# Adding the two parts of the attention heads on VectorE before TensorE transposes them

**Profiler page.** The page is one execution under the profiler, slowest core; times in us unless marked ns, Lnnn a source line. Parts: engine busy times, 40 slices in busy tenths (PEclk is TensorE's granted clock), DMA queues, the critical chain, the costliest instruction groups (busy, mean ns, idle before and its releaser), DMA issues.

```text
span 869.7 us, 15410 instructions; the slowest of 8 cores (865.8 to 869.7 us)
## 1 busy us (share of the span) xinstructions
PE 741.4 (85%) x4599; PEld 371.2 (43%) x4674; DVE 479.0 (55%) x1314; ACT 439.3 (51%) x850; POOL 107.5 (12%) x164
## 2 busy tenths in 40 slices
PE   0746888989999999999687888689999999999994
PEld 0733444545555555554333333234444444444442
DVE  3337868787788779999777776874500210000010
ACT  1132256868788877776766888565033100233000
POOL 7021000001000000000112333223120001000010
PEclk9999899999999999999888999999999999999997
DMA  8999997359999994101526999988999213100113
GB/s 162 175 161 168 239 236 180 100 146 211 172 167 142 138 136 120 49 26 38 157 67 109 180 229 215 197 191 177 217 181 166 63 25 49 24 1 1 25 25 48
DMA packets 43187, 111.19 MB, mean 128 GB/s; under 512 B 5857, under 2 KB 6113, under 8 KB 43106
## 3 DMA queue, kind: packets, MB, share of 16 engines
q0 software_dynamic: 26784, 65.28, 49.0%
q1 hardware_dynamic: 16322, 44.92, 18.1%
HBM read 104.14 MB, written 52.43 MB: 180 GB/s over the span
## 4 chain that ended last, share of the span: by engine, by line
PE 63%; DVE 11%; issue 10%; ACT 7%; DMA 7%; POOL 1%; DVEq 1%; ACTq 0%; another core or an unknown queue 0%; POOLq 0%; SPq 0%
PE pX L1480 6%; PE pCR L1480 6%; PE pVA L1292 6%; PE pVB L1294 6%; PE pX L1336 5%; PE pCR L1336 5%; DMA WVb<-WV 5%; PE pVB L1496 3%; PE pCB L1496 3%; PE pCA L1495 3%; PE pVA L1495 3%; ACT ob L567 3%; PE pX L1415 2%; PE pVB L1429 1%; PE pVA L1428 1%
## 5 line engine op out<-in xcount | busy, mean ns | idle before, releaser
L1294 PE MATMUL pVB<-WVb,hT 128*128 128x512 bf16 x256 | 100.1, 391 | 0.5 <-issue 0.3
L1292 PE MATMUL pVA<-WVb,hT 128*128 128x512 bf16 x252 | 98.6, 391 | 1.7 <-DVE big L1071 1.6
L1229 DVE TENSOR_TENSOR h<-pVA,Rb 128x512 f32<-128x512 f32 x4 | 2.8, 691 | 108.6 <-PE pVB L1498 108.6
L1336 PE MATMUL pX<-OWb,ob 128*128 128x512 bf16 x256 | 60.6, 380 | 1.1 <-ACT ob L567 1.0
L1480 PE MATMUL pX<-OWb,x 128*128 128x512 bf16 x253 | 60.3, 379 | 0.2
L1336 PE MATMUL pCR<-OWb,ob 128*128 128x512 bf16 x255 | 60.3, 379 | 0.1
L1480 PE MATMUL pCR<-OWb,x 128*128 128x512 bf16 x249 | 59.8, 379 | 0.4
L708 ACT ACTIVATE WVb<-pX,hcol 128x512 bf16<-128x512 f32 x16 | 11.0, 687 | 90.1 <-PE pX L1480 90.1
L567 ACT ACTIVATE ob<-pX,bvF 128x128 bf16<-128x128 f32 x128 | 36.5, 367 | 30.7 <-PE pX L1320 30.7
L404 POOL TENSOR_SCALAR n2g<-n2c 128x1 f32<-128x1 f32 x32 | 7.1, 223 | 297.2 <-ACT big L582 203.5
L523 ACT ACTIVATE hbf<-x,nb,rs 128x1024 bf16<-128x1024 f32 x32 | 39.7, 1239 | 3.9 <-DVE nb L924 3.7
(11 more groups left out here) (352 smaller groups left out, 1806.1 us busy)
## 6 DMA issues: line engine op xcount, KB each, us to landing
x<-x_in SPq DMA_DIRECT2D x32, 512.0 KB, 12.4
y<-x SPq DMA_DIRECT2D x32, 512.0 KB, 14.5
x<-wmod POOLq DMA_DIRECT2D x24, 512.0 KB, 49.1
y<-x POOLq DMA_DIRECT2D x24, 512.0 KB, 7.3
d_hw<-hw POOLq DMA_DIRECT2D x4, 2048.0 KB, 89.9
x<-d_hw POOLq DMA_DIRECT2D x4, 2048.0 KB, 15.0
x<-hw POOLq DMA_DIRECT2D x4, 2048.0 KB, 38.8
d_h<-ob SPq DMA_DIRECT2D x20, 256.0 KB, 3.7
```

The costliest lines, as they stand in the source:

```text
L1292: e.matmul(T["pVA"], T["hT"][:, j * 128:(j + 1) * 128], T["WVb"][:, j * 1024: j * 1024 + 512], start=(j == 0), stop=(j == 7))
L1294: m = e.matmul(T["pVB"], T["hT"][:, j * 128:(j + 1) * 128], T["WVb"][:, j * 1024 + 512: (j + 1) * 1024], start=(j == 0), stop=(j == 7))
L1336: m = e.matmul(T[bank], T["outT"][:, j * 128:(j + 1) * 128], T["OWb"][:, j * 1024 + half * 512: j * 1024 + half * 512 + 512], start=(j == ...
```

**Timings so far.**

- median of 3 runs: 872.18 us (871.26 to 875.44)
- span of the profiled execution, slowest core: 869.7 us
- spans of the 8 cores: 865.8 to 869.7 us
- PE / DVE / ACT busy, of the span: 741.4 / 479.0 / 439.3 us
- attention rounds: about 60 to 415 us of the span
- granted TensorE clock, core shown: 0.971 of full speed, 1.00 from 101 to 404 us

**Computes.**

```python
values = jnp.einsum('bnw,hwa->bhna', x, value_weight)
cross, diag, extra = (cexp(cross), cexp(diag), cexp(extra))
num = jnp.cumsum(cross * values, axis=2) * p2e * extra + values * diag
den = jnp.cumsum(cross, axis=2) * p2e * extra + diag
out = num / den
return jnp.einsum('bhna,hwa->bnw', out, output_weight)
...
x = x + ga * attn(layernorm(x) * (1 + ca) + sa)
x = x + gb * ffn(layernorm(x) * (1 + cb) + sb)   # light on all, heavy on 1024 routed tokens
```

**Modification.** VectorE gets a third operation per round, `both_parts`: it adds `t2` to `t1` in place, both bf16 in SBUF. `heads_turn` waits for that sum and multiplies only it, 8 products a round in the place of 16. The waits that protect `t1` and `t2` from being overwritten move accordingly. Besides, eight pairs of semaphores are merged under new names with raised counts (`wq0` and `hw1_0` become `wq_hw1_0`, and so on).

```diff
     def own_part(c):
         if c > 0:
-            e.wait_ge(S["ot_b"], c)
+            e.wait_ge(S["tsum"], c)
         e.wait_ge(S["ab"], c + 1)
...
     def past_part(c):
+        if c > 0:
+            e.wait_ge(S["ot_b"], c)
         e.wait_ge(S["cum"], c + 1)
...
+    def both_parts(c):
+        e.wait_ge(S["t2"], c + 1)
+        e.wait_ge(S["t1"], c + 1)
+        e.tensor_tensor(T["t1"], T["t1"], T["t2"], ALU.add).then_inc(S["tsum"], 1)
...
         own_part(c)
         past_part(c)
+        both_parts(c)
...
     def heads_turn(c):
-        e.wait_ge(S["t2"], c + 1)
-        e.wait_ge(S["t1"], c + 1)
+        e.wait_ge(S["tsum"], c + 1)
...
-                e.matmul(T[bank][:, b * 128:(b + 1) * 128], T["t1"][:, at: at + 128], T["idb"], start=True, stop=False)
-                m = e.matmul(T[bank][:, b * 128:(b + 1) * 128], T["t2"][:, at: at + 128], T["idb"],
-                             start=False, stop=True)
+                m = e.matmul(T[bank][:, b * 128:(b + 1) * 128], T["t1"][:, at: at + 128], T["idb"],
+                             start=True, stop=True)
```

More of the change, by code:

```diff
@@ L51 @@
 SEMS = (
[2 rows of a table removed]
+    "consts_sp", "consts_pool", "cvec", "wq_hw1_0", "wq_hw1_1", "wq_hw1_2", "wq_hw1_3",
+    "wv0", "wv1", "wv2", "wv3", "k123", "ow_hw2_0", "ow_hw2_1", "ow_hw2_2", "ow_hw2_3", "wga", "wcb", "wsb", "wgb", "rt_lg",
     "lb2", "hb2", "lw1", "lw2", "rl0", "rl1", "rl2", "rl3", "jsh", "usq",
[1 row of a table removed]
+    "goff",
     "hg0", "hg1", "hg2", "hg3", "ya0", "ya1", "ya2", "ya3", "y0", "y1", "y2", "y3",
@@ L61 @@
     "ln_mv", "bn", "ln_sum", "ln_mu", "ln_sq", "ln_rs", "ln_nb", "hn", "hn_tp", "hTe", "kproj", "vals", "kk_c", "kk_d", "cr", "dw",
-    "dens", "den_read", "den_s", "ab", "cv", "cum", "t2", "t1", "car", "ot_a", "ot_b", "oTe", "o_a", "o_b", "xh_a", "xh_b",
+    "dens", "den_read", "den_s", "ab", "cv", "cum", "t2", "t1", "tsum", "car", "ot_a", "ot_b", "oTe", "o_a", "o_b", "xh_a", "xh_b",
     "mean2", "sq2", "s1", "rs2", "p2clip",
@@ L281, in sp_program @@
         load_x(c)
-    e.wait_ge(S["ow1"], 16)
+    e.wait_ge(S["ow_hw2_1"], 16)
     load_x(4)
-    e.wait_ge(S["ow2"], 16)
+    e.wait_ge(S["ow_hw2_2"], 16)
     load_x(5)
-    e.wait_ge(S["ow3"], 16)
+    e.wait_ge(S["ow_hw2_3"], 16)
     for c in range(6, 11):
@@ L365, in pool_program @@
     for s8 in range(8):
-        e.dma_start(T["wq"][s8], T["wmod"][s8 * 128:(s8 + 1) * 128, 0:2048]).then_inc(S[f"wq{s8 // 2}"], 16)
+        e.dma_start(T["wq"][s8], T["wmod"][s8 * 128:(s8 + 1) * 128, 0:2048]).then_inc(S[f"wq_hw1_{s8 // 2}"], 16)
     e.dma_start(T["idb"], T["c_id"]).then_inc(S["consts_pool"], 16)
@@ L385, in pool_program @@
         e.dma_start(T["OWb"][:, k * 2048:(k + 1) * 2048].rearrange("p (s o) -> p s o", s=2),
-                    T["OW"][k * 256:(k + 1) * 256, :].rearrange("(s p) o -> p s o", p=128)).then_inc(S[f"ow{k}"], 16)
+                    T["OW"][k * 256:(k + 1) * 256, :].rearrange("(s p) o -> p s o", p=128)).then_inc(S[f"ow_hw2_{k}"], 16)
     e.wait_ge(S["modf_mm"], 1)
@@ L438, in pool_program @@
                 e.dma_start(T["v_hw1b"][:, p * 8192:(p + 1) * 8192].rearrange("p (s o) -> p s o", s=8),
-                            T["d_hw1"].rearrange("(s p) o -> p s o", p=128)[:, :, p * 1024:(p + 1) * 1024]).then_inc(S[f"hw1_{p}"], 16)
+                            T["d_hw1"].rearrange("(s p) o -> p s o", p=128)[:, :, p * 1024:(p + 1) * 1024]).then_inc(S[f"wq_hw1_{p}"], 16)
     add_row(NACC - 1)
@@ L457, in pool_program @@
         e.dma_start(T["v_hw2b"][:, p * 8192:(p + 1) * 8192].rearrange("p (s o) -> p s o", s=8),
-                    T["hw2"][p * 1024:(p + 1) * 1024, :].rearrange("(s p) o -> p s o", p=128)).then_inc(S[f"hw2_{p}"], 16)
+                    T["hw2"][p * 1024:(p + 1) * 1024, :].rearrange("(s p) o -> p s o", p=128)).then_inc(S[f"ow_hw2_{p}"], 16)
     for n in range(4, NG):
@@ L967, in out_fold @@
             w = T["OWb"][:, s * 1024:(s + 1) * 1024]
-            e.wait_ge(S[f"ow{s // 2}"], 16)
+            e.wait_ge(S[f"ow_hw2_{s // 2}"], 16)
             e.scalar_tensor_tensor(w, w, 2.0, T["v_GAb"], ALU.mult, ALU.mult).then_inc(S["folded"], 1)
@@ L1241, in pe_program @@
         if s8 % 2 == 0:
-            e.wait_ge(S[f"wq{s8 // 2}"], 32)
+            e.wait_ge(S[f"wq_hw1_{s8 // 2}"], 32)
         for b in range(16):
@@ L1476, in heavy_w1 @@
         if j == 0 and b % 8 == 0:
-            e.wait_ge(S[f"hw1_{b // 8}"], 16)
+            e.wait_ge(S[f"wq_hw1_{b // 8}"], 48)
         for s in range(8):
@@ L1492, in heavy_w2 @@
             if n == 0 and b % 8 == 0:
-                e.wait_ge(S[f"hw2_{b // 8}"], 16)
+                e.wait_ge(S[f"ow_hw2_{b // 8}"], 32)
             lhs = T["gTh"][b][:, t * 128:(t + 1) * 128]
```

**Estimate beforehand.** VectorE, TensorE and ScalarE pace the 32 attention rounds by turns, TensorE 94% busy in regular rounds, VectorE nearly gapless in late ones. Losses of 5, 0.6 and 2.5 us were summed as 872.2 + 8, about 880.5 us, range 875.5 to 887.

**After the run.** Change in run time: +1.3%.

The changed kernel takes 884.87 us (median; 883.93 to 885.87), the kernel before 872.45 us in the same comparison. By these medians it is 12.4 us slower. The ratio is 1.0134, with a 95% interval of 1.0115 to 1.0153, which is 11.7 us. The profiled execution spans 882.8 us on its slowest core, against 869.7 us.

What follows compares the result with a forecast made beforehand.

Steps and rivals of the forecast that it cites:

- the eight late rounds: Attention rounds from 340 us, VectorE busy 10.57 of 11 us: the sum lengthens each by 0.6 us, 5 us in all.
- the last turn of heads: End of the attention rounds: the sum adds 0.6 us once more before this turn.
- the rounds between 160 and 198 us: VectorE's tail leads straight into the gates there; four or five such rounds give another 2.5 us.
- The saved products are worth nothing: Heads' turn on TensorE: eight products fewer, 0.44 us a round, bring nothing; TensorE only waits longer before the cumulative products.
- The rival: Regular rounds: if ScalarE's evacuation paces them, starting 0.22 us earlier wins in some 20 rounds, about 869 us; no separate chance.
- The sum hides in the regular rounds: Regular rounds, 10.11 us apart: the sum falls into VectorE's idle time around the gates and costs nothing.
- The price of the sum: VectorE behind the past part: a bf16 sum of 1024 elements, estimated at 0.6 us between rows of 497 and 1205 ns.
- Nothing later gives it back: After the attention rounds, which end near 415 us: no later stage was seen that would give the loss back.

**Why the prediction was right in direction, and where its terms were off.**

The change made the kernel 12.4 us slower (872.45 to 884.87 us, ratio 1.0134, interval 1.0115 to 1.0153). The forecast was 880.5 us, 8 us slower, with a range of 875.5 to 887 us that held the result. Its terms were 5 us for the eight late rounds (they begin near 329 us, not at 340 as it says), 0.6 us for the last turn of heads and 2.5 us for the rounds between 160 and 198 us, 8.1 us in all, which makes 880.3; measured, these made 6.6, 0.8 and 2.4 us, and some 3 us fell where the forecast had nothing.

The main cause is VectorE's time for the added sum, in rounds where VectorE has no gap to take it. In rounds 23 to 30 VectorE was already busy without a break but for 0.24 us a round, and each round grew by about 0.8 us; the eight together went from 84.57 to 91.21 us, 6.6 of the 12.4 us. Rounds 7 to 9, in which VectorE also makes modulation rows, grew by another 2.4 us, and round 0 by 0.8. With the sum left out and everything else of the change in place (the own part is then missing from the output), the same stretches take 84.43, 36.36 and 7.70 us, as before, and the kernel 873.63 us beside 870.71 us for the kernel before in those runs. With the sum kept in rounds 10 to 21 alone, the kernel takes 871.39 us, no difference.

**The saved products are worth nothing: right.** The prediction said that TensorE would only wait longer for the weighted values, which stand next in its queue. With 8 products and no sum rounds 10 to 22 take 131.49 us, to the hundredth what they took with 16, and TensorE's wait ahead of the cumulative products grew by 0.45 us a round, the time of the eight products. With 16 products put back beside the sum, rounds 23 to 30 take 91.17 us against 91.21. The rival, that ScalarE's copies of the turned heads would start earlier and win this in some 20 rounds, for 869 us, falls with this.

**The sum hides in the regular rounds: right but for 0.7 us.** The forecast put it at nothing in rounds 10 to 22, where VectorE has idle time. Eleven of these 13 rounds kept their 10.11 us. Two, rounds 13 and 20, took 0.35 to 0.38 us more, by a stall of VectorE whose cause stays open (below). With the sum in rounds 10 to 21 alone, rounds 10 to 22 take 131.52 us against 131.49.

**The price of the sum, 0.6 us: too small, and this is the term that failed.** The operation itself was well estimated: 0.69 us long, with the next one 0.61 us after its start. The Trainium skill, in "VectorE: DVE Perf Modes", section "Rules for kernel authors", gives an operation on two tensors twice the rate when both are bf16 and lie in SBUF; the trace agrees, 693 ns for the sum against 1205 ns for a product of the same size with one float32 source. What was missed is where the sum stands. It reads what the operation directly ahead of it writes, so it starts 0.79 us after that one, where independent neighbours start 0.60 us apart. Moved behind two operations that do not feed it, it cost 0.61 us: rounds 23 to 30 fell from 91.21 to 89.59 us, 0.20 us each. Eight late rounds at 0.79 us make 6.3 us, and one stall more among them adds 0.35 us; measured, they grew by 6.6 us, and the forecast had 5. The last turn of heads came 0.8 us later, where the forecast had 0.6.

**The rounds between 160 and 198 us: the total right by luck, its parts not.** Four or five rounds at 0.6 us were to give 2.5 us. Only three rounds, 7 to 9, of 11 to 13 us each, lie in that stretch; at 0.8 us they made 2.4 us. Too many rounds and too low a price cancelled.

**Not foreseen.** Round 0 pays 0.8 us. Rounds 1 to 6 are 1.7 us longer by the median, though cores differ by 4 us there, and round 5 by 1.0 us of that (12.40 to 13.38), with a fall of TensorE's granted clock on seven cores of eight, where it was two before. This is not the sum's time alone: with 8 products and no sum, round 5 took 14.72 us. Cores of the kernel before took 11.84 to 14.86 us in that round, so how much of the 12.4 us belongs here stays open.

**Nothing later gives it back: right, within 1 us.** Round 31 starts 12.2 us later, and from there to the end the two kernels take about the same, 454.9 us before and 454.4 us after.

**What to carry to other kernels.**

Moving work from a busy engine to a less busy one is priced stretch by stretch: VectorE was busy 55% of the whole span and 79% of the regular rounds, but 96% of the late ones, and there the added operation is paid in full, while twelve of the same operations in the regular rounds cost nothing. What is taken off the donor counts only if its next instruction is not already waiting for somebody else; here TensorE's 0.44 us a round turned into 0.45 us of waiting. And an operation placed straight behind the one whose output it reads waits for it, here 0.79 us from start to start in the place of 0.60: put something independent between them, 0.19 us each here.

**What the runs showed that was not expected.**

**A wait on the operation just ahead costs time on VectorE.** Independent operations of 0.68 us start 0.60 us apart; the sum, which waits for its neighbour ahead, starts 0.79 us after it, and no gap is marked for it in the timeline, since the records leave only 0.11 us between them. The small operations of every round show the same step. Here is the changed kernel; the first line's result is read by the second:

```profile
401.32 0.17 DVE L1039 TENSOR_TENSOR dc<-dc,dw 128x16 f32<-128x16 f32 x1
401.60 0.17 DVE L1043 TENSOR_TENSOR dc<-dc,dw 128x16 f32<-128x16 f32 x1
```

They start 0.28 us apart, while L1034, which waits for nothing of L1033, starts 0.09 us behind it (401.04 and 401.13 us): again 0.19 us. The Trainium skill, "VectorE: DVE Perf Modes", section "The DRAIN you can't avoid", reports of eight copies in a row that a semaphore after each costs nothing extra. Here a wait for the operation just ahead does cost: taken away from its producer, the same sum cost 0.20 us less in each late round. The measurement decides.

**TensorE's clock in round 5.** In this round TensorE waits long for VectorE's weighted values: 2.67 us in the kernel before (2.88 on the core of its page, where the record of the first product behind the wait is missing), 3.11 us with eight products. On the core that its page shows, the changed kernel then ran the next products at a granted clock of 0.59 of full speed, mean of the stretch, and eight output products took 2.98 us instead of 1.89. The kernel before kept 1.00 on the core of its page, but not on all: on core 0 the stretch has 0.65, and the round took 13.81 us. The columns are stretch, span, PE, PEld, DVE, ACT, POOL, granted clock, DMA and GB/s; first before, then before on core 0, then changed:

```profile
139.00:143.00 4.00, 3.84 (x18) 1.80 (x20) 3.90 (x8) 1.84 (x4) 0.00 (x0) 1.00 0.92 251
```
```profile
138.90:142.40 3.50, 3.50 (x12) 1.36 (x11) 3.40 (x6) 0.70 (x2) 0.00 (x0) 0.65 0.96 262
```
```profile
139.70:143.40 3.70, 3.70 (x11) 1.39 (x12) 3.53 (x6) 1.68 (x4) 0.00 (x0) 0.59 0.96 255
```

In round 5 the granted clock fell to 0.50, the lower level of 1.2 GHz, on two of the eight cores of the kernel before, on seven of the changed kernel, on seven with 16 products beside the sum, on seven with the sum later in the queue, on all eight with 8 products and no sum, and on one with the sum in rounds 10 to 21 alone. That last kernel has the merged semaphores too, which speaks against them; it has neither the sum nor the missing products in its first rounds, and the four kernels with seven or eight such cores have one of the two or both. The idle time alone does not decide it: with 16 products and the sum, most cores waited 2.7 us and fell, while core 0 of the changed kernel waited 3.12 us and kept 1.00. Each count is of one execution, and what tips the clock was not settled.

**Small stalls of VectorE with no partner named.** Single rounds are 0.35 us longer, the same ones on all cores: round 29 in the kernel before, rounds 13, 20, 25 and 29 in the changed one. In the timeline VectorE starts an operation some 0.35 us late there. Such places stand in other rounds as well, which are no longer for it. First round 17 of the kernel before, then rounds 11, 13 and 25 of the changed one:

```profile
276.57 0.17 DVE L1034 TENSOR_TENSOR run<-pTOT,run 128x16 f32<-128x16 f32 x1 [0.21 <-issue]
```
```profile
220.80 0.18 DVE L1039 TENSOR_TENSOR dc<-dc,dw 128x16 f32<-128x16 f32 x1 [0.38 <-issue]
...
242.99 0.69 DVE L1062 TENSOR_TENSOR cvt<-pVA,crbf 128x512 bf16<-128x512 f32 x1 [0.96 <-PE pVB L1302]
...
365.20 0.18 DVE L1020 TENSOR_TENSOR kk<-kk,p2s 128x16 f32<-128x16 f32 x1 [0.28 <-issue]
```

The first two lie in regular rounds, which still took 10.11 us, the second of them with the sum in place. In round 13 the stall falls on the weighted values themselves, which start after 0.96 us of idle time where those of other regular rounds have 0.61, and the round took 10.47 us. The last lies in round 25, where VectorE has no idle time: 11.66 us against 11.30 of its neighbours. So in these rounds the place of a stall decides whether it shows. What makes the stalls, and why their places differ from kernel to kernel, was not tested. Three rounds more with one make about 1 us.
